# Line attention in another order: scores across the loop's end, projection in halves, norms around the division

**Profiler page.** The page is one execution under the profiler, slowest core; times in us unless marked ns, Lnnn a source line. Parts: engine busy times, 40 slices in busy tenths (PEclk is TensorE's granted clock), DMA queues, the critical chain, the costliest instruction groups (busy, mean ns, idle before and its releaser), DMA issues.

```text
span 869.4 us, 14381 instructions
## 1 busy us (share of the span) xinstructions
PE 707.1 (81%) x5027; PEld 519.3 (60%) x5027; DVE 524.2 (60%) x1131; ACT 372.2 (43%) x600; POOL 240.6 (28%) x369
## 2 busy tenths in 40 slices
PE   2699999467499997478888859999998986499995
PEld 2698888354377775256555525565565654377773
DVE  1367776778388887545767324255356444388886
ACT  1112221234177674156657712344444443276662
POOL 6244450523000000435645450232232233000000
PEclk9679998789599999678879955799999999599998
DMA  8500000000000001300000000000000000000000
GB/s 289 197 1 1 0 1 0 1 0 0 0 1 1 1 0 64 130 1 2 1 0 0 2 0 0 2 2 2 1 0 0 0 2 2 0 0 7 13 13 18
DMA packets 6222, 16.38 MB, mean 19 GB/s; under 512 B 1361, under 2 KB 4257, under 8 KB 5025
## 3 DMA queue, kind: packets, MB, share of 16 engines
q1 hardware_dynamic: 4736, 7.98, 2.5%
q0 software_dynamic: 1440, 7.80, 2.5%
HBM read 14.80 MB, written 1.05 MB: 18 GB/s over the span
## 4 chain that ended last, share of the span: by engine, by line
issue 37%; PE 35%; DVE 19%; ACT 5%; POOL 3%; DVEq 0%; DMA 0%; ACTq 0%; POOLq 0%; SPq 0%
PE psum L1156 4%; PE psum L1389 3%; PE psum L1428 3%; PE psum L1190 3%; PE psum L1511 3%; PE psum L1390 2%; PE psum L1514 2%; ACT probs L655 2%; PE psum L1440 2%; DVE head_max L1098 2%; DVE reach_part L928 1%; PE psum L1408 1%; DVE sum_inv L1073 1%; DVE line_a L1025 1%; PE psum L1356 1%
## 5 line engine op out<-in xcount | busy, mean ns | idle before, releaser
L449 POOL TENSOR_TENSOR rstd<-var,half 128x2 f32<-128x2 f32 (+1 forms) x40 | 30.6, 764 | 364.2 <-DVE var L828 328.7
L513 POOL TENSOR_SCALAR_AFFINE_SELECT probs<-probs 128x512 f32<-128x512 f32 x128 | 82.2, 667 | 109.7 <-ACT probs L655 109.6
L655 ACT ACTIVATE probs<-psum 128x768 f32<-128x768 f32 x128 | 97.5, 810 | 18.5 <-PE psum L1413 13.7
L982 DVE TENSOR_TENSOR h_gated<-h_act,psum 128x1024 f32<-128x1024 f32 x64 | 78.0, 1219 | 35.8 <-ACT h_act L619 21.0
L667 ACT ACTIVATE packs<-psum 128x512 fp32r<-128x512 f32 x64 | 38.2, 600 | 109.1 <-PE psum L1390 109.1
L989 DVE TENSOR_TENSOR h_lo<-h_gated,h_hi 128x1024 fp32r<-128x1024 f32 x64 | 78.1, 1220 | 1.7 <-ACT h_hi L628 1.5
L628 ACT ACTIVATE h_hi<-h_gated 128x1024 fp32r<-128x1024 f32 x64 | 68.3, 1067 | 21.6 <-PE psum L1314 20.6
L1097 DVE TENSOR_REDUCE head_max<-psum 128x2 f32<-128x256 f32 x64 | 27.0, 422 | 71.8 <-PE psum L1514 71.8
L438 POOL TENSOR_TENSOR prod<-qt,kt 128x256 f32<-128x256 f32 (+8 forms) x72 | 47.7, 698 | 33.2 <-PE psum L1156 26.5
L1312 PE MATMUL psum<-h_hi,down_hi 128*128 128x512 f32 x128 | 51.7, 404 | 5.1 <-DVE h_lo L989 5.1
L1389 PE MATMUL psum<-qk_hi,rep 128*128 128x256 f32 x128 | 49.0, 396 | 8.0 <-DVE qk_lo L1066 7.3
(11 more groups left out here) (263 smaller groups left out, 1601.7 us busy)
## 6 DMA issues: line engine op xcount, KB each, us to landing
rep<-d_const POOLq DMA_DIRECT2D x1, 2048.0 KB, 8.1
up_hi<-d_w POOLq DMA_DIRECT2D x2, 1024.0 KB, 7.2
down_hi<-d_w POOLq DMA_DIRECT2D x2, 1024.0 KB, 9.1
w_up<-d_w SPq DMA_DIRECT2D x1, 1280.0 KB, 9.7
w_down<-d_w SPq DMA_DIRECT2D x1, 1280.0 KB, 11.8
w_up<-d_w SPq DMA_DIRECT2D x1, 1024.0 KB, 4.8
w_down<-d_w SPq DMA_DIRECT2D x1, 1024.0 KB, 6.9
d_out<-xn SPq DMA_DIRECT2D x8, 128.0 KB, 1.8
```

The costliest lines, as they stand in the source:

```text
L513: last = pool.affine_select(out=blocks, in_=blocks, compare_op=ALU.is_ge, fill=0.0, base=0, pattern=[[0, 4], [1, P]], channel_multiplier=-1)
L655: act.activation(probs[:, r % 2, 2 * pair:2 * pair + 2, :], psum[:, 2 + 2 * pair:4 + 2 * pair, 0:3 * P], ACT.Exp, scale=(LINE_SCALE, SCALE ...
L982: dve.tensor_tensor(h_gated[:, u % 2, :, :], h_act[:, u % 2, :, :], bank[2 + u % 2][:, None, :].to_broadcast([P, HC, W]), ALU.mult).then_i ...
```

**Timings so far.**

| | before |
|---|---|
| time, median of 3 runs | 867.65 us (866.7 to 873.26) |
| the profiled execution, its own time | 871.12 us |
| span of the profile | 869.4 us |
| TensorE matmul busy | 707.1 us (81%) |
| VectorE busy | 524.2 us (60%) |
| ScalarE busy | 372.2 us (43%) |
| GpSimd busy | 240.6 us (28%) |
| attention products of the line attention (L1440), first and last start | 378.0 and 503.1 us |

**Reference program.**

```python
x_prev = jnp.pad(x[:, :-1, :], ((0, 0), (1, 0), (0, 0)))
bg = jnp.concatenate([x, x_prev], axis=-1)
q1, q2 = bg @ W1_q.T, bg @ W2_q.T            # each (B, T, 16, 4)
k1, k2 = x @ W1_k.T, x @ W2_k.T
q = _plucker_lines(q1, q2)                   # 6 products of pairs, divided by their norm
k = _plucker_lines(k1, k2)
logits = einsum('bhtc,bhsc->bhts', q, k @ J6.T) * 6 ** -0.5
attn = softmax(where(causal, logits, -inf))
o = einsum('bhts,bhsd->bhtd', attn, x @ Wv.T + bv)
x = _layernorm(x + o @ Wo.T + bo)
```

**Patch.** The lists of steps of the four engines are put in another order. The first group's key scores and exponentials of a sequence are done at the end of the iteration before. The projection is two steps, one for each half of the tokens. The norms are three functions; the last of them and the Newton steps run one iteration later, around the division. The copy of the projection stands behind the exponentials of the third group.

```diff
--- before.py
+++ after.py
@@ -523,8 +523,8 @@
                                               line_in[:, :, 1, :, one:one + 1].to_broadcast(wide), ALU.mult)
                 last.then_inc(prod_b, 1)
 
-            pipelined(pool, [(mask_v, 1), (bind(causal, 0), 1), (line_products, 3), (bind(causal, 1), 1), (copy_x, 4),
-                             (bind(causal, 2), 1), (of_layer(ln_scale, 2), 0), (bind(causal, 3), 1)])
+            pipelined(pool, [(bind(causal, 0), 1), (mask_v, 1), (bind(causal, 1), 1), (bind(causal, 2), 1), (copy_x, 4),
+                             (line_products, 3), (bind(causal, 3), 1), (of_layer(ln_scale, 2), 0)])
 
 
             pool.wait_ge(experts_loaded, 2 * 16)
@@ -681,8 +681,11 @@
                 return [(lambda b, pair=pair: probabilities(b, r, pair, att), 1) for pair in (0, 1)]
 
             act.wait_ge(attention_setup, 5)
-            pipelined(act, [(sums_out, 0)] + both(0) + [(line_inputs, 3), (features_out, 0)] + both(1) + [(high_parts, 2)]
-                      + both(2) + [(bind(pack_out, 0), 2), (bind(pack_out, 1), 2)] + both(3)
+            def ahead(steps):
+                return [(f, off + 1) for f, off in steps]
+
+            pipelined(act, [(sums_out, 0)] + both(1) + [(features_out, 0)] + both(2) + [(line_inputs, 3), (high_parts, 2)]
+                      + both(3) + [(bind(pack_out, 0), 2), (bind(pack_out, 1), 2)] + ahead(both(0))
                       + [(bind(pack_out, 2), 2), (bind(pack_out, 3), 2), (of_layer(to_features, 2), 0)])
 
 
@@ -1025,6 +1028,8 @@
                     last = dve.tensor_tensor(line_a[:, :, :, lo:hi], line_in[:, :, 1, :, one + 1:4],
                                              line_in[:, :, 0, :, one:one + 1].to_broadcast(wide), ALU.mult)
                 last.then_inc(prod_a, 1)
+
+            def line_squares(b):
                 dve.wait_ge(prod_a, b + 1)
                 dve.wait_ge(prod_b, b + 1)
                 dve.tensor_tensor(line_a[:, :, :, :], line_a[:, :, :, :], line_b[:, :, :, :], ALU.subtract)\
@@ -1032,6 +1037,8 @@
                 dve.wait_ge(line_raw, b + 1)
                 dve.tensor_tensor(line_sq_[:, :, :, :], line_a[:, :, :, :], line_a[:, :, :, :], ALU.mult)\
                    .then_inc(line_sq, 1)
+
+            def first_guess(b):
                 dve.wait_ge(line_sq, b + 1)
                 dve.tensor_reduce(line_ss[:, :, :], line_sq_[:, :, :, :], AX.X, ALU.add).then_inc(ss_raw, 1)
                 dve.wait_ge(ss_raw, b + 1)
@@ -1042,6 +1049,7 @@
 
                 dve.tensor_scalar(line_rn[:, :, :].bitcast(I32), line_ss[:, :, :].bitcast(I32), -0.5, RSQRT_START,
                                   ALU.mult, ALU.add).then_inc(rn_ready, 1)
+
             def newton(b, k):
                 n = (3 * NEWTON + 1) * b + 3 * k
                 dve.wait_ge(rn_ready, n + 1)
@@ -1084,9 +1092,10 @@
                 dve.tensor_tensor(o_rows[:, :, :].rearrange("p t (h e) -> p t h e", h=H), turned[:, :, :, 0:DH],
                                   head_inv[:, :, :, None].to_broadcast([P, TILES, H, DH]), ALU.mult).then_inc(on_ready, 1)
 
-            pipelined(dve, [(divide_rows, 0), (v_out_rows, 3), (line_norms, 3), (of_layer(residual, 2), 0), (low_parts, 2),
-                            (bind(newton, 0), 3), (of_layer(moments, 2), 0), (bind(newton, 1), 3),
-                            (of_layer(scale_rows, 2), 0), (bind(newton, 2), 3), (line_unit, 3)])
+            pipelined(dve, [(first_guess, 2), (bind(newton, 0), 2), (divide_rows, 0), (bind(newton, 1), 2),
+                            (bind(newton, 2), 2), (line_unit, 2), (v_out_rows, 3), (of_layer(residual, 2), 0),
+                            (low_parts, 2), (line_norms, 3), (of_layer(moments, 2), 0), (line_squares, 3),
+                            (of_layer(scale_rows, 2), 0)])
 
 
             def maxima(b, r):
@@ -1344,21 +1353,22 @@
             experts(0)
 
 
-            def line_project(b):
-                pe.wait_ge(xs_ready, b + 1)
-                if not isinstance(b, int) or b > 1:
-                    pe.wait_ge(rep_out_even, 2 * (b - 1))
-                    pe.wait_ge(rep_out_odd, 2 * (b - 1))
-                else:
-                    pe.wait_ge(line_out, b)
-                    pe.wait_ge(vrow_ready, b)
-                for t in range(TILES):
-                    pe.matmul(bank[t][:, 0:3 * D], xs[:, 1 + t * P:1 + (t + 1) * P], w_line[:, 0:3 * D],
-                              start=True, stop=False)
-
-                    last = pe.matmul(bank[t][:, 0:D], xs[:, t * P:(t + 1) * P], w_line[:, 3 * D:4 * D],
-                                     start=False, stop=True)
-                last.then_inc(lp_ready, 1)
+            def line_project(b, t):
+                if t == 0:
+                    pe.wait_ge(xs_ready, b + 1)
+                    if not isinstance(b, int) or b > 1:
+                        pe.wait_ge(rep_out_even, 2 * (b - 1))
+                        pe.wait_ge(rep_out_odd, 2 * (b - 1))
+                    else:
+                        pe.wait_ge(line_out, b)
+                        pe.wait_ge(vrow_ready, b)
+                pe.matmul(bank[t][:, 0:3 * D], xs[:, 1 + t * P:1 + (t + 1) * P], w_line[:, 0:3 * D],
+                          start=True, stop=False)
+
+                last = pe.matmul(bank[t][:, 0:D], xs[:, t * P:(t + 1) * P], w_line[:, 3 * D:4 * D],
+                                 start=False, stop=True)
+                if t == TILES - 1:
+                    last.then_inc(lp_ready, 1)
 
             def turn_lines(b):
                 pe.wait_ge(line_ready, b + 1)
@@ -1470,12 +1480,12 @@
                 pe.matmul(bank[0][:, 0:L], w_att[:, D:2 * D], ot[:, :], start=True, stop=True).then_inc(o_ready, 1)
 
             pe.wait_ge(attention_setup, 5)
-            pipelined(pe, [(bind(key_scores, 0), 1), (turn_heads, 0), (line_project, 3), (bind(key_scores, 1), 1),
-                           (turn_divided, 0), (bind(attend_ones, 0), 1), (turn_lines, 2), (line_output, 0),
-                           (bind(key_scores, 2), 1), (bind(attend_ones, 1), 1), (of_layer(turn_sum, 2), 0),
-                           (bind(pack, 0), 2), (bind(pack, 1), 2), (bind(key_scores, 3), 1), (bind(pack, 2), 2),
-                           (bind(attend_ones, 2), 1), (bind(pack, 3), 2), (of_layer(turn_rows, 2), 0),
-                           (bind(attend_ones, 3), 1)])
+            pipelined(pe, [(bind(key_scores, 1), 1), (turn_heads, 0), (bind(line_project, 0), 3), (turn_divided, 0),
+                           (bind(key_scores, 2), 1), (bind(line_project, 1), 3), (bind(attend_ones, 0), 1),
+                           (line_output, 0), (turn_lines, 2), (bind(key_scores, 3), 1), (bind(attend_ones, 1), 1),
+                           (of_layer(turn_sum, 2), 0), (bind(pack, 0), 2), (bind(pack, 1), 2),
+                           (bind(attend_ones, 2), 1), (bind(key_scores, 0), 2), (bind(pack, 2), 2), (bind(pack, 3), 2),
+                           (of_layer(turn_rows, 2), 0), (bind(attend_ones, 3), 1)])
 
             def latent(b):
                 n = B + b
```

**Estimate beforehand.** No engine is full; a loop of waits between engines sets 17.5 us a sequence. A path of 9.4 instead of 9.95 us and perhaps 0.3 us from early scores led to 0.5 to 1.4 us a sequence: 862 us, between 850 and 871.

**After the run.** The kernel now needs 0.99% more time.

With the change the kernel takes 878.21 us (median of 4 runs, 874.2 to 880.83) against 868.01 us (866.7 to 873.26): the ratio is 1.0099, with a 95% interval of 1.0057 to 1.0141. It is slower by 1%, and it lies above the range that was forecast.

A forecast was written before the change was run, and what follows sets the result against it.

The forecast's parts named there:

- the norm steps ahead of the residual: On VectorE, norms of sequence j+3 run ahead of the residual while TensorE waits; the change takes some 4.5 us from there.
- the projection copy would stand behind the third exponentials: On ScalarE, the copy waits behind exponentials that need the first attention product, and the line transposes need the copy.
- the new path: From head-sum copy to first packing product, through attention product, exponentials, projection copy, values, transposes, high and low parts: 9.4 us, not 9.95.
- the order behind the packs would change little: After the packing products: ScalarE's early exponentials precede the last two pack copies; early scores save perhaps 0.3 us.
- six sequences would gain alike: Over the line attention: 0.5 to 1.4 us gained a sequence, 3 to 8 us over six.
- The rival that was named: Early exponentials delay last pack copies and next projection by 1.5 us a sequence, giving 872 us; no chance of its own.

**Why the prediction was wrong.**

**The main cause.** The part of the change that was expected to gain does gain: with the new order of VectorE's steps alone, all else as before, the kernel takes 0.985 of the time before (0.979 to 0.990). Two other moves in the same change take that gain and more. ScalarE copies the projection only behind the third group's exponentials, which wait for an attention product; and GpSimd takes the power for the layer norm's scale only behind the fourth group's mask, which waits for the last exponentials. With both steps put back, and the rest of the change kept, the kernel takes 0.987 (0.984 to 0.991) instead of 1.010; with either alone it takes 1.002. Each of the two is enough to make the iteration wait, so putting one back gives only part: with the power put back, TensorE still waits 8.4 us at the line transposes in four iterations, and with the copy put back its wait for the normalized rows rises from 4.0 to 8.5 us. The power alone, put late into the kernel with the new norms, brings it from 0.985 to 1.012.

**That the norm steps ahead of the residual held the iteration** was right: moving them alone shortened the period from 17.5 to 15.0 us. Part of that came with TensorE's clock (0.97 instead of 0.81); in an iteration that ran at full clock in both kernels it was 1.1 us (15.9 to 14.8).

**That the projection copy would stand behind the third exponentials** was foreseen and put into the new path, with 9.4 us from the head copy to the first packing product, against 9.95 before. That sum was too small, and it is one of the two steps that failed: it took 9.98 us. By the end of the projection copy the path was only 0.1 us behind the sum (7.1 us after the head copy against 7.0). The other 0.5 us lie behind it, in the 0.03 to 0.15 us between the end of each step and the start of the next on another engine, which the sum put at nothing. The residual did come earlier (7.6 us after the head copy instead of 8.8), but the line transposes waited for the copy, 8.4 us in four iterations, so the front half of the iteration gained nothing.

**That the order behind the packs would change little** is the other step that failed, and alone it is enough for the whole loss. The prediction counted 0.3 us from early scores and did not count GpSimd's list, where the power had changed places with the mask. A power ahead of the mask starts when the variance is ready; behind it, it waits for the second attention product, the exponentials and the mask. TensorE then waits for the scaled rows, in its own order ahead of the last attention product: 11.4 us from the first head copy to the last, 2.8 us before. Put late into the kernel with the new norms, the power alone lengthened an iteration at full clock from 14.5 to 16.8 us, with the same busy time of TensorE. That the steps of an engine run in the order of its list is what makes a misplaced step costly: in that kernel GpSimd idled 2.49 us ahead of a mask whose data had not come, and for the last 2.0 of them the variance for the next step on its list lay ready. The Trainium skill, on the page "PSUM — Partial Sum Buffer", in the section "Engine vs sequencer instructions", says that the queues of ScalarE, VectorE and GpSimdE are strictly first in, first out, and that matmuls start and complete in program order; that trace agrees, with the 2.0 us for which the ready power stood behind the mask.

**That six sequences would gain alike** left out the drain. The four full iterations gained 1.3 us together, and that beside a better clock (0.90 instead of 0.81), while TensorE's time without work in them rose from 10.4 to 14.8 us. The three last ones, two of which have no projection and no line products left, lost 4.0 us (42.3 to 46.3 us), mostly to the rows, for which TensorE waited 7.4 us there instead of 2.8.

**The rival that was named** had the right side, but with 872 us less than half of the loss (4 of 10 us), and another mechanism: early exponentials that delay the last pack copies and with them the next projection. With both late steps put back, the early exponentials are still there and the kernel is faster by 1.3%, so they were not the main cost; a small one is not excluded.

**What to carry to other kernels.**

Where every engine runs a fixed list, read each move in the diff as a new place in a queue: for each moved step ask what the step ahead of it waits for, on every engine, and not only on the one whose work is rearranged. A step of one microsecond that starts when its input is ready belongs ahead of a step whose input comes later, above all when a transposition on the busiest engine waits for it. And take a change of several moves apart: here one part was worth 1.5%, and two small exchanges more than undid it.

**What the runs showed of the hardware that was not expected.**

A gain can come through the clock. In four iterations of the kernel before, TensorE was without work for 10.4 of 70.2 us; with the norms alone for 10.5 of 60.0 us. The 10.2 us that were won lie in its busy time, 59.84 against 49.49 us for the same 556 matmuls seen in the trace, at a granted clock of 0.81 and 0.97. In one iteration of the kernel before the clock was 1.00 up to 434 us; in the last 4 us of that TensorE was busy for 2.50, and from 438 to 442 us the packs ran at 0.50, which is 1.2 GHz. With the norms alone the idle time lay in smaller pieces (at most 1.3 us in these four iterations, 1.6 us before), and the packs of most iterations ran at full clock, 2.4 GHz: the low and high products of a pack started 0.12 us apart instead of 0.21. That the smaller pieces are the reason is not shown: the changed kernel, with pieces of up to 2.1 us, had a clock of 0.90, above the 0.81 of the kernel before.

VectorE's steps with two inputs in SBUF wait for GpSimd's masks. In the kernel after, a Newton step on 128x64 elements took 0.22 us alone and 0.61 or 0.55 us when it started while GpSimd's mask of the second group ran. That mask is two instructions of 0.64 us each:

```profile
423.79 0.64 POOL L513 TENSOR_SCALAR_AFFINE_SELECT probs<-probs 128x512 f32<-128x512 f32 x1 [1.32 <-ACT probs L655]
...
423.89 0.61 DVE L1056 TENSOR_TENSOR line_t<-line_rn 128x64 f32<-128x64 f32 x1
...
424.38 0.64 POOL L513 TENSOR_SCALAR_AFFINE_SELECT probs<-probs 128x512 f32<-128x512 f32 x1
...
424.53 0.55 DVE L1058 SCALAR_TENSOR_TENSOR line_t<-line_t,line_ss 128x64 f32<-128x64 f32 x1
...
425.38 0.22 DVE L1056 TENSOR_TENSOR line_t<-line_rn 128x64 f32<-128x64 f32 x1
```

The Trainium skill, on the page "SBUF — State Buffer", in the section "Summary: rules for kernel authors", says that when VectorE has two SBUF inputs while a GpSimd operation reads SBUF, the second one to issue is blocked until the first is done. This trace agrees: the two steps ended 0.08 us after the mask instruction under which each had started (424.50 after 424.42, 425.09 after 425.01), and the other eleven Newton steps in this trace that started under a mask and took over 0.5 us ended 0.07 to 0.08 us after the end of one.
